# Routed feed-forward over leaf slots: plain fp32 leaf products with the weights stationary, two leaves side by side in TensorE's halves, re-timed routing, and filler products in the tail

## What was changed

Second stage: the first layer has the leaf's `w1` (128 x 64) as the stationary operand and the turned rows moving; leaf a of a pair writes partitions 64a to 64a+63 of one bank, so its output comes out turned already, both leaves in one tile. The copy side by side, the turning of hidden rows and the high and low parts go; the second layer is one plain fp32 product per leaf, from partitions 64a on, into banks of its own. The bias of the first layer goes into the ReLU of ScalarE, its columns made once by a small product; results are copied out by VectorE instead of ScalarE. Rings are deeper (8 loads, 6 results). Weights and biases come as prepared tables in few transfers, `w1` of all branches, `w2` of the first and the biases during the first stage.

First stage: the routing steps sit at other units; the shift and position arithmetic moves from VectorE to GpSimd; the scatters of batch b-1 are issued in the next batch's first units. In the tail only the 4 scatters of branch q stay, the 8 of k and v are issued in the second stage between weight copies; products of `identb` with `ks` whose output nobody reads are put into the tail.

```diff
-STATS2_AT, NORM2_AT, RANK_AT, PAGES_AT = 12, 13, 19, 21
-ROUTE_A = {15: [("yT", k) for k in range(KC)], 18: [("one",)]}
-ROUTE_D = {17: [("node",)], 20: [("start",)], 23: [("pos", 0), ("pos", 1)]}
-SCATTER_AT = (24, 25, 26, 27)
-
-
-def uses_d(more, route):
+class Route:
+
+
+    def __init__(self, stats, norm, yT, node, one, rank, start, page, pos, scatters):
+        self.stats, self.norm, self.rank, self.page, self.scatters = stats, norm, rank, page, scatters
+        self.a = {yT: [("yT", k) for k in range(KC)], one: [("one",)]}
+        self.d = {node: [("node",)], start: [("start",)], pos: [("pos",)]}
+
+
+ROUTES = {"batch": Route(12, 16, 17, 18, 19, 20, 22, 23, 27, {}),
+          "last": Route(6, 8, 9, 10, 11, 12, 13, 16, 18, {19: (0, 1), 24: (2, 3, 4), 25: (5, 6, 7), 26: (8, 9), 27: (10, 11)}),
+          "tail": Route(0, 1, 2, 3, 4, 5, 6, 7, 8, {})}
+LATE = {0: (0, 1, 2), 1: (3, 4, 5), 2: (6, 7, 8), 3: (9, 10, 11)}
...
+        w2q = sb("w2q", [P, LEAVES, D])
+        work = sb("work", [P, 6656])
+        y1 = sb("y1", [P, T, D])
+        biases = sb("biases", [P, BR, BW], BF16)
...
+        def scatter_rows(pool, b, n):
+
+            r, t = divmod(n, T)
+            at = T * (b - 1) + t
+            pool.indirect_dma_start(sorted_in, bass.IndirectOffsetOnAxis(ap=place[:, r, at:at + 1], axis=0),
+                                    y1[:, t, :], None).then_inc(scattered[r], 16)
...
+                load(work[:, 0:BR * W1], w1_tables, w1_loaded)
+                sp.wait_ge(parts_done, 3 * B)
+                load(bias_raw, c_bias, bias_loaded)
...
+                def positions(b):
+
+                    pool.wait_ge(page_set, b)
+                    pool.tensor_scalar(shift[:, :], rank_p[:, :], tile[:, 12:13], tile[:, 10:11], ALU.is_gt,
+                                       ALU.mult).then_inc(p_links, 1)
+                    pool.wait_ge(p_links, 2 * b - 1)
+                    pool.tensor_tensor(shift[:, :], shift[:, :], rank_p[:, :], ALU.add).then_inc(p_links, 1)
+                    pool.wait_ge(p_links, 2 * b)
+                    pool.tensor_tensor(position[:, :], shift[:, :], onehot_p[:, :], ALU.mult).then_inc(pos_set, 1)
...
+                            for n in LATE.get(u, ()) if b > 1 else ():
+                                scatter(b - 1, n)
+                            route("batch", b, u)
...
                 normalise_2(B)
-                for n in range(BR * T):
+                positions(B)
+                for n in range(T):
                     scatter(B, n)
...
-                    rlink(b, "shift", dve.tensor_scalar(shift[:, :], rank[:, :], thresh, step_p, ALU.is_gt, ALU.mult))
-                    rlink(b, "position", dve.scalar_tensor_tensor(out=shift[:, :], in0=rank[:, :], scalar=first,
-                                                                  in1=shift[:, :], op0=ALU.add, op1=ALU.add))
-                    dve.tensor_tensor(position[:, :], shift[:, :], onehot[:, :], ALU.mult).then_inc(pos_set, 1)
...
+                dve.wait_ge(bias_loaded, 16)
+                dve.tensor_copy(bias_p[0], bias_raw).then_inc(bias_split, 1)
+                dve.wait_ge(bias_split, 1)
+                dve.tensor_tensor(bias_rem, bias_raw, bias_p[0], ALU.subtract).then_inc(bias_split, 1)
+                dve.wait_ge(bias_split, 2)
+                dve.tensor_copy(bias_p[1], bias_rem).then_inc(bias_split, 1)
+                dve.wait_ge(bias_split, 3)
+                dve.tensor_tensor(bias_p[2], bias_rem, bias_p[1], ALU.subtract).then_inc(bias_split, 1)
+                dve.tensor_scalar(bias_p[0], bias_p[0], part_c[:, 0:1], None, ALU.mult).then_inc(bias_split, 1)
+                dve.wait_ge(bias_split, 5)
+                dve.scalar_tensor_tensor(out=bias_p[1], in0=bias_p[1], scalar=part_c[:, 1:2], in1=bias_p[0], op0=ALU.mult,
+                                         op1=ALU.add).then_inc(bias_split, 1)
+                dve.wait_ge(bias_split, 6)
+                dve.scalar_tensor_tensor(out=flat(biases[:, :, :]), in0=bias_p[2], scalar=part_c[:, 2:3], in1=bias_p[1],
+                                         op0=ALU.mult, op1=ALU.add).then_inc(bias_split, 1)
...
+                def keep_warm(count):
+
+                    for _ in range(count):
+                        pe.matmul(ps_o[:, :], identb[0:SK, :], ks[0:SK, 0, 0:N], start=True, stop=True)
...
-                for u in range(UNITS):
+                for u, count in enumerate((0, 0, 32, 5, 4, 0, 14, 0, 24)):
+                    keep_warm(count)
                     route(("tail", B), u)
-
-
+                keep_warm(36)
...
+            DEEP, LOADS, YT, HID, OUTS = 4, 8, 3, 3, 6
+            HALF = P // 2
+            w2 = [w2q, sb2("w2k", [P, LEAVES, D]), sb2("w2v", [P, LEAVES, D])]
+            chosen = sb2("chosen", [P, BR, NR * BR], BF16)
...
+            def half(a):
+
+                return slice(HALF * a, HALF * (a + 1))
+
+            def bias_rows(a):
+
+                return slice(HALF * a, HALF * a + NR * PARTS)
+
             def t_bank(p):
                 return ps[:, p % 2, :].rearrange("p (a k n) -> p a k n", a=2, k=KC)
 
-            def l1_bank(p):
-                return ps[:, 2 + p % 2, 0:2 * LEAF_W].rearrange("p (a h) -> p a h", a=2)
-
-            def th_bank(p):
-                return ps[:, 4 + p % 2, 0:2 * P].rearrange("p (a n) -> p a n", a=2)
-
-            def o_bank(p):
-                return ps[:, 6 + p % 2, :].rearrange("p (a d) -> p a d", a=2)
+            def h_bank(p):
+                return ps[:, 2 + p % 2, 0:P]
+
+            def o_banks(p):
+                return ps[:, 4 + 2 * (p % 2):6 + 2 * (p % 2), 0:D]
...
+                    if p in (0, SLOTS // 2, SLOTS):
+                        r = p // (SLOTS // 2)
+                        sp.wait_ge(scattered[r], 16 * T * B)
+                    if p >= LOADS:
+                        sp.wait_ge(t_full, p - LOADS + 1)
                     n = len(members(p))
-                    sp.dma_start(y_in[:, p % 6, 0:n, :], pair_rows(sorted_in, p)).then_inc(in_loaded[p % 6], 16)
+                    sp.dma_start(y_in[:, p % LOADS, 0:n, :], pair_rows(sorted_in, p)).then_inc(in_loaded[p % LOADS], 16)
...
-                load_w1(sp, w1[0], 0, w1_loaded[0])
-                for r in range(BR):
-                    sp.wait_ge(scattered[r], 16 * T * B)
-                load_pair(0)
-                for r in range(BR):
-                    for k in range(PARTS):
-                        at = slice(NR * k, NR * (k + 1))
-                        sp.dma_start(bias_raw[at, r, 0:D], ffn[r][5]).then_inc(bias_loaded, 16)
-                        sp.dma_start(bias_raw[at, r, D:BW], ffn[r][3]).then_inc(bias_loaded, 16)
-                load_pair(1)
-                load_pair(2)
-                load_w1(sp, w1[1], 1, w1_loaded[1])
-                load_w2(sp, raw2, 1, raw2_loaded)
-                sp.wait_ge(bias_split, 4)
-                for k in range(PARTS):
-                    at = slice(NR * k, NR * (k + 1))
-                    sp.dma_start(biases[at, :, :], bias_p[k][at, :, :]).then_inc(bias_moved, 16)
-                load_w1(sp, w1[2], 2, w1_loaded[2])
-                for p in range(3, 6):
+                    sp.dma_start(pair_rows(sorted_out, p), o_out[:, p % OUTS, 0:n, :]).then_inc(out_stored[p % OUTS], 16)
+
+                for p in range(LOADS):
                     load_pair(p)
-                for p in range(6, PAIRS2 + 9):
+                load_table(sp, flat(w2[1][:, :, :]), w2_tables[1], w2k_loaded)
+                load_table(sp, flat(w2[2][:, :, :]), w2_tables[2], w2v_loaded)
...
                 pool.wait_ge(leaf_set, 1)
-                pool.wait_ge(w1_loaded[0], 16 * KC)
-                pool.wait_ge(w2q_split, 4)
+                pool.wait_ge(w1_loaded, 16)
+                pool.wait_ge(w2q_loaded, 16)
                 for p in range(PAIRS2):
                     for a in members(p):
                         r, s = divmod(2 * p + a, SLOTS)
-                        if s == 0 and r > 0:
-                            pool.wait_ge(w1_loaded[r], 16 * KC)
-                            pool.wait_ge(w2_split, 4 * r)
+                        if s == 0 and r == 1:
+                            pool.wait_ge(w2k_loaded, 16)
+                        if s == 0 and r == 2:
+                            pool.wait_ge(w2v_loaded, 16)
                         leaf = pool.value_load(leaf_of[0:1, r, s:s + 1], min_val=0, max_val=LEAVES - 1)
                         if p >= DEEP and a == 0:
                             pool.wait_ge(l2_full, p - DEEP + 1)
-                        w1_flat = w1[r][:, :, :, :].rearrange("p l k h -> p (l k h)")
                         pool.tensor_copy(w1s[:, p % DEEP, a, :, :].rearrange("p k h -> p (k h)"),
-                                         w1_flat[:, bass.ds(leaf * (KC * LEAF_W), KC * LEAF_W)])
+                                         work[:, W1 * r:W1 * (r + 1)][:, bass.ds(leaf * (KC * LEAF_W), KC * LEAF_W)])
```

(178 more changed lines are left out.)

260 lines of the change are left out of this document (120 added, 140 removed).

## The computation

```python
def _fff(x, node_w, node_b, w1, b1, w2, b2):
    cur = zeros(N)
    for _ in range(4):
        score = einsum('nd,nd->n', xf, node_w[cur]) + node_b[cur]
        cur = 2 * cur + 1 + (score >= 0)
    sel = one_hot(cur - 15, 16)
    hidden = relu(einsum('nd,ldh->lnh', xf, w1) + b1[:, None, :]) * sel.T[:, :, None]
    return einsum('lnh,lho->no', hidden, w2) + sel @ b2
...
x = x + xattn(layernorm(x), ctx, Wq, Wkv, Wout, bout)
q, k, v = fff(layernorm(x), q_...), fff(layernorm(x), k_...), fff(layernorm(x), v_...)
x = x + softmax(q @ k.T / 16) @ v
```

## The kernel as it stood

| | value |
|---|---|
| time, median of 3 | 1836.4 us |
| profiled execution | 1837.54 us, span 1835.8 us |
| granted TensorE clock, mean | 0.792 |
| busy: PE, PEld, DVE | 1549.8, 887.5, 905.1 us |
| busy: ACT, POOL | 752.0, 502.2 us |

### One profiled run, no edit

How to read it: one execution, slowest core, us unless ns; L and a number is a source line. 1 busy time by engine, 2 the same in 40 slices (tenths; PEclk the granted TensorE clock), 3 DMA queues, 4 the chain that set the end, 5 groups by cost and what they waited for, 6 DMA issues and landing times. The chain is left out here.

```text
span 1835.8 us, 23741 instructions
## 1 busy us (share of the span) xinstructions
PE 1549.8 (84%) x8485; PEld 887.5 (48%) x8485; DVE 905.1 (49%) x1557; ACT 752.0 (41%) x1570; POOL 502.2 (27%) x851
## 2 busy tenths in 40 slices
PE   5989989989989899899899561399999999967777
PEld 4343434434434335335343121277777777746766
DVE  4866667767777677577677321121121111114554
ACT  2356555555555456555556330122222222213332
POOL 4121033133232231330331133111111111126551
PEclk8699999999989989999999775555555555557998
DMA  5835754245054153333441211825222222223442
GB/s 115 187 74 112 219 103 82 53 53 110 24 75 110 20 86 82 40 74 72 53 83 28 46 46 41 174 81 127 81 81 81 81 81 81 66 75 112 123 124 64
DMA packets 143735, 156.98 MB, mean 86 GB/s; under 512 B 25911, under 2 KB 124932, under 8 KB 143620
## 3 DMA queue, kind: packets, MB, share of 16 engines
q1 hardware_dynamic: 133588, 129.26, 31.8%
q0 software_dynamic: 9216, 25.18, 4.8%
q10 hardware_dynamic: 816, 1.05, 0.2%
HBM read 59.00 MB, written 58.33 MB: 64 GB/s over the span
## 5 line engine op out<-in xcount | busy, mean ns | idle before, releaser
L655 ACT ACTIVATE shared<-ps_a 128x512 f32<-128x512 f32 (+1 forms) x1020 | 459.4, 519 | 314.7 <-PE ps_a L1010 308.3
L779 DVE TENSOR_REDUCE rowmax<-ps_d 128x1 f32<-128x640 f32 (+3 forms) x512 | 506.8, 1019 | 162.7 <-PE ps_d L991 156.7
L1010 PE MATMUL ps_a<-qs,ks 98*128 98x512 bf16 (+1 forms) x1020 | 288.4, 360 | 10.9 <-DMA qs<-mrow 6.9
L1028 PE MATMUL ps_o<-shared,v_sb 128*17 128x512 f32 (+3 forms) x2048 | 241.8, 543 | 45.4 <-POOL shared L586 41.2
L988 PE MATMUL ps_d<-ks,qs 96*128 96x512 bf16 x512 | 210.3, 411 | 47.2 <-DVE rowmax L779 30.9
L1399 DVE COPY s_sb<-ps 128x128 f32<-128x128 f32 x141 | 34.4, 286 | 353.9 <-PE ps L1458 353.9
L1010 PEld LDWEIGHTS ps_a<-qs,ks 98*128 98x128 bf16 x1020 | 79.2, 101 | 218.6 <-ACT shared L655 128.4
L1457 PE MATMUL ps<-w1s,yT 128*128 128x64 f32 x564 | 156.9, 434 | 17.1 <-issue 17.1
L1352 ACT ACTIVATE hA<-ps 128x256 fp32r<-128x256 f32 (+1 forms) x71 | 27.2, 382 | 349.7 <-PE ps L1467 349.7
L990 PE MATMUL ps_d<-ks,qs 96*128 96x128 bf16 (+3 forms) x512 | 163.0, 318 | 0.0
L1457 PEld LDWEIGHTS ps<-w1s,yT 128*128 128x128 f32 x564 | 130.7, 322 | 37.3 <-issue 32.9
(11 more groups left out here) (176 smaller groups left out, 2099.8 us busy)
## 6 DMA issues: line engine op xcount, KB each, us to landing
ks<-work SPq DMA_DIRECT2D x192, 128.0 KB, 4.8
sorted_in<-zeros SPq DMA_DIRECT2D x8, 2304.0 KB, 11.5
y_in<-sorted_in SPq DMA_DIRECT2D x70, 256.0 KB, 2.9
sorted_out<-o_out SPq DMA_DIRECT2D x70, 256.0 KB, 2.1
qs<-work SPq DMA_DIRECT2D x192, 64.0 KB, 4.2
work<-in_x_dram SPq DMA_DIRECT2D x8, 512.0 KB, 6.0
ctx_in<-in_ctx_dram SPq DMA_DIRECT2D x8, 512.0 KB, 6.3
res<-in_x_dram SPq DMA_DIRECT2D x8, 512.0 KB, 5.1
```

Source lines behind the costliest of these rows:

```text
L655: act.activation(probs[:, u % 3, h, c:N], a_slot(own, ("e", u, h))[:, c:N], ACT.Exp, scale=SCALE1).then_inc(a_done, 1)
L779: dve.tensor_reduce(rowmax[:, h // HG, t, h % HG:h % HG + 1], s[:, 0:N + P * (t + 1)], AX.X, ALU.max, negate=True).then_inc(d_done, 1)
L1010: pe.matmul(s[:, c:N], ks[0:SK + 2, HG * g + h, tiles(jt)], qs[0:SK + 2, HG * g + h, c:N], start=True, stop=True).then_inc(a_full, 1)
L1028: mm = pe.matmul(ps_o[32 * h:32 * h + VW, c:N], v_sb[:, jt, HG * g + h, :], probs[:, u % 3, h, c:N], start=(jt == 0), stop=(jt == JT - 1))
```

## Measured

New time over old: 0.7942, so faster.

The kernel after the change takes 1457.15 us (median of 4 runs, 1455.82 to 1464.38), beside 1836.36 us before: a ratio of 0.7942, with a 95% interval of 0.7915 to 0.7968.

What follows compares the result with a forecast made beforehand. The prediction took TensorE, busy 98% at clock 0.50, to bound the slot stage. From 1836 us it took 266 for the slots, 35 for the tail and 5 for attention and last stage: 1530 us, range 1460 to 1615.

Steps and rivals of the forecast that it cites:

- What bounds the stage: Slot stage: TensorE bounds it, busy 98% at clock 0.50, 465 us for 71 pairs, 6.55 us a pair.
- Two leaves side by side: Slot products: the halves overlap as the four attention heads do, at most 0.29 us for 256 columns, 0.58 at half clock.
- The price of a pair: Slot stage: a pair takes about 3.8 us at half clock and half of that, 1.9, at full clock.
- The sum over the stage: Slot stage: 2.8 us a pair with waits in the short rings, 199 us in all, so -266 us.
- What holds the clock: Slot stage: denser products, entered warm from the filler, hold the clock for most of the stage.
- Other bounds close by: Slot stage: transfers of 135 us, 1.9 us a pair, and GpSimd's copies of 1.2 us a pair lie close.
- The tail: Tail, idle for 86 us with 13.6 us of products: eight scatters and late bias and weight loads leave it, -35 us.
- The attention: Attention: taken together with the kernel's final stage as -5 us.
- Its fear: Attention: GpSimd's new routing work delays every batch's masks by 7 us (+50), within a case ending at 1841 us; slower 0.03.
- The last stage: Final stage of the kernel: taken together with attention as -5 us.

## Looking back

### Why the prediction was right in direction and too small

**What bounds the stage (right).** The prediction took the 465 us over 141 leaf slots as bound by TensorE, busy 98% at half clock, 6.55 us for a pair of slots. After the change TensorE is still the bound: 1.92 us a pair, and over the stage it is busy 140.2 of 148.6 us.

**Two leaves side by side (right, from weak evidence).** The overlap was inferred from the four heads of the attention, whose 543 ns instructions come one per 118 ns; instructions overlap in such records even when each fills the whole array (282 of 405 ns fill 79.8 us), so this suggested the overlap and did not prove it. With zero padding, so that each leaf's product filled the whole array, the pair took 2.90 us in place of 1.92, the stage 205.5 us in place of 148.6, and the kernel 1522.3 us (one run) in place of 1457.2. And the last slot, alone in its pair, took as long for its two layers as two slots do together (0.65 us beside 0.66, 0.54 beside 0.53). The Trainium skill, "TensorE: Matmul & The Clock Gate", section "Part 3: Packing small matmuls — row/col tiling", says that small matmuls with different positions in the array can run in it concurrently. This case agrees: the 282 second-layer instructions fill 51.2 us as halves and 79.8 us over the whole array.

**The price of a pair (right at both clocks, at full clock partly by luck).** Forecast were about 3.8 us at half clock and, as half of that, 1.9 at full clock; the trace has 3.47 and 1.92. The 0.3 us too much at half clock come from the second layer with its bias: 1.6 to 1.9 us forecast, 1.37 measured. But full clock does not halve the time of a pair: 3.47 to 1.92 is a factor of 1.81. A price put too high and a gain put too high cancelled.

**The sum over the stage (the step that failed).** From the two prices the prediction made 2.8 us a pair and 199 us. That is about 63 us above 71 pairs at full clock, set aside for stretches at half clock and waits in the short rings; 12.3 us of it came. The stage averaged 2.09 us a pair, 148.6 us. 71 pairs at 1.92 us are 136.3 us. The other 12.3 us are three pairs mostly at half-clock durations (3.08 us from 1117.04 on and 6.69 us from 1133.78 on, together 4.0 us more than at full clock), one wait of 3.4 us between them for an input load while the DMA share was 1.00, and about 5 us of short waits, most of them for GpSimd's weight copies. The term was 266 us and measured 314. This alone is 48 of the 73 us that the forecast was short.

**What holds the clock (outcome right, the way to it wrong).** The prediction expected the stage to be "entered warm from the filler". It was not: the filler ended at 1106.3 us, TensorE then waited 5.9 us for the stage to begin, and the first pair of slots had half-clock durations (3.08 us); from 1120.1 us on they were those of full clock. Without the filler the kernel took 1464.7 us, the stage was entered at 0.50 as well, had full-clock durations 1.8 us after its first first-layer product and took 146.7 us. With the filler the clock fell once more, around the 3.4 us wait for an input load, and the products had raised it again after another 6.7 us. The old products, entered at 1.00 behind 23 us of dense filler, were at 0.50 again within 6 us and stayed there, and the old kernel took 1854.5 us (one run). So the clock follows from the form of the slot products; what in the form decides it stays open. The Trainium skill, "TensorE: Matmul & The Clock Gate", section "What's actually happening", says that the throttled state is the default and that activity releases it. The filler's rise and the new products' agree; the old products' row, busy 98% at clock 0.50 for 465 us, shows that the busy share of a profile's row does not tell which level is granted.

**Form and clock apart.** At half clock the form took a pair from 6.52 to 3.47 us, which over 71 pairs is 216 us; the clock took it from 3.47 to 1.92, another 110 us; the 12.3 us of half-clock pairs and waits are paid back. 216 + 110 - 12 = 314.

**Other bounds close by (right for the transfers, GpSimd only in part counted).** Transfers were put at 1.9 us a pair, from a DMA share of 0.29 over 465 us. After, the share is 0.85 over 155 us, which is 132 us of transfers again; they ended last once, in the wait of 3.4 us. GpSimd's weight copies were put at 1.2 us a pair. They still take that, but another 33.4 us pass between them in which GpSimd waits for nothing that the profile shows, which makes about 1.7 us a pair (an estimate from these busy and idle times). In 11 pairs of the second half of the stage the copies ended last: the first layer starts 0.10 us behind the end of a weight copy each time (1241.82 and 1241.92, for one), and the 11 waits add up to 3.7 us. With both bounds this near, a still faster form of the products should gain little here; no run shows it.

**The tail (right).** Forecast -35 us, measured -35.4 (83.5 to 48.1 from the end of attention to the first product of a first layer). The timelines of before and after share it out: the burst of scatters shrinks from 15.0 to 4.9 us (4 in place of 12), the stretch from the second stage's first product of any kind to its first product of a first layer, where the bias and weight loads stood, from 33.3 to 4.9 us, and the stretch from the end of attention to the first scatter, now with the position arithmetic on GpSimd, grows from 27.0 to 30.7. No run took one of these parts alone. The filler did not shorten the tail by more than about 1 us.

**The attention (missed).** The prediction took attention and the last stage as -5 us together; they gave -31.3, of which -25.9 in the attention, all of it in the last batch. There GpSimd, which works in order, stood 33.7 us at a split of the `w2` table into its high and low parts, whose load had only been issued at 1034.5, and the causal masks behind it kept TensorE waiting 17.1 us in one piece, of 25.5 us of waits for masks in all. With the splits moved away and nothing else, the old kernel took 1813.5 us in place of 1835.0, and the waits fell to 9.2 us. The plain fp32 form needs no split, so this wait went with it. The waits fell further, to 2.0 us, in the full change, where the scatters are spread over units; this was not run by itself. A few us of this batch vary without a known reason: the new first stage took 98.2 us for it in the full change, 98.5 without the filler and 102.1 with the padded products, all with the same code. The trace of before had the wait in plain sight; the prediction looked at stages where the diff adds work and not at what it lets go. Its fear, that the position arithmetic now on GpSimd delays the masks of each batch, did not come true: the start of the output projection of the seventh batch moved from 964.8 to 965.5 us.

**The last stage.** The -5.4 us are not the change's for certain. The code there is the same, and the stage took 191.7 to 194.8 us in three executions of the old kernel and its variants, and 189.4, 194.0 and 194.3 us in the full change, without the filler and with the padded products.

**The main cause of the outcome:** the slot stage fell from 462.7 to 148.6 us, which is 314 of the 381 us between the spans: about two thirds of it because a pair has fewer and overlapping products (6.52 to 3.47 us at the same clock), a third because these products raise the granted clock from 0.50 to 1.00.

### What to carry to other kernels

Where a stage has TensorE "busy" at clock 0.50, price the new form at both clocks and let the range reach both prices. No row of before tells which of the two a new form will get; here it got full clock nearly throughout, and a middle value cost 48 us of forecast. Fix the form of the products before filling idle time with filler: the filler did not hold the clock of the old form and was not needed by the new one. And read the waits for an in-order engine in every stretch where the diff takes work off it: a load waited for ahead of a mask costs what the engine behind the mask waits (here 17 us of TensorE's time), not the busy time of the instruction that is taken away (1 us).

### What the runs showed of the hardware

- The granted clock does not follow from the busy share: the old slot products, 98% busy, stayed at 0.50 for 463 us; with the new ones the durations went from half clock to full clock 3.1 us after the first product of a first layer (1117.04 to 1120.12), and 1.8 us after it in the run without the filler (1122.00 to 1123.75).
- A drop from 1.00 to 0.50 came within 6 us of the first old products, after 23 us of filler (clock 0.68 over 1205 to 1210 us, 0.50 from then on). Another came with idle time: the filler of the full change ended at 1106.3 us, and after a wait of 5.9 us the products had half-clock durations; so had those behind the 3.4 us wait in the slot stage, for 6.7 us.
- Two products of half the array side by side took as long as one alone: 0.66 and 0.65 us for the first layer, 0.53 and 0.54 for the second.
- Zero padding cost no clock: with each product over the whole array the clock was 0.99 over 190 us.
- At the head of the slot stage eight input loads, the two `w2` tables (2 MB each) and five more input loads were issued one behind the other, with four of GpSimd's scatters beside them: 386 GB/s at a DMA share of 1.00 over 15 us. The second table landed 16.3 us after its issue, and the ninth input load, behind the tables, kept TensorE waiting 3.4 us:

```profile
1115.00:1130.00 15.00, 14.87 (x122) 10.08 (x124) 3.71 (x7) 6.98 (x14) 12.76 (x34) 0.84 1.00 386
```
